# Experts layer: combine weights in two 12-bit parts, selector products of two neighbouring pairs issued together

## What was changed

The combine weights are now cut into two 12-bit parts in place of three bf16 parts. VectorE copies the 32 weights four times side by side (`wts4`), TensorE transposes them as 32-bit values, ScalarE copies the 128 rows rounded to 12 bits, and VectorE replaces row blocks 1 and 3 by the remainder (`low_rows`). So rows 0 to 63 and rows 64 to 127 hold the same two parts, and so does the selector. The selector products of an even step and the next are issued together, one on each half of the rows, behind the even step's gate, up and down products. They have their own semaphore, and they wait for the hidden product of the step just before. The transposes move from step 16 to step 15. GpSimd makes the 32-bit selector once. Some semaphores of the setup are merged.

```diff
-    k.sele = load("sele", [3 * NEXP, PAIRS * P], d["c_sele"], BF16, when=LATE)
+    k.sele = load("sele", [P, PAIRS * P], None, BF16)
+    for r in range(2):
+        LATE.append((k.sele[64 * r:64 * r + 64, :], d["c_sele"][0:2 * NEXP, :]))
...
-        cT = [sb(f"cT{s}", [3 * NEXP, GROUP], BF16) for s in range(2)]
+        cT = [sb(f"cT{s}", [P, GROUP], F32R) for s in range(2)]
+        sele = sb("sele", [P, PAIRS * P], F32R)
...
-                pe.wait_ge(cparts_ready, i + 1)
+                pe.wait_ge(wts_ready, i + 1)
                 for t in range(TILES):
-                    last = nc.tensor.transpose(ps_cT[:, t * P:(t + 1) * P], cparts[:, t, :], k.identb[:])
+                    last = nc.tensor.transpose(ps_ln[:, t * P:(t + 1) * P], wts4[:, t, :], k.ident[:])
...
+                last.then_inc(guc, 1)
+
+            def weights(i, s, p, first):
+
                 if p == 0:
+                    if first:
+                        pe.wait_ge(sele_done, 1)
                     pe.wait_ge(cT_done, i + 1)
-                if p < PAIRS:
-                    pe.wait_ge(hid_done, NP * i + p + 1)
-                    last = nc.tensor.matmul(ps_c[(p + s) % 2][:], k.sele[:, w], cT[s][:], start=True, stop=True)
-                last.then_inc(guc, 1)
+                pe.wait_ge(hid_done, NP * i + (p + 2 if p else 1))
+                for r in range(2):
+                    rows, w = slice(64 * r, 64 * r + 64), slice((p + r) * P, (p + r + 1) * P)
+                    last = nc.tensor.matmul(ps_c[(p + r + s) % 2][:], sele[rows, w], cT[s][rows, :], start=True, stop=True)
+                last.then_inc(spread_done, 1)
...
-                between = {} if last else {0: centre, 1: var, 3: spread, 5: route, 16: turn}
+                between = {} if last else {0: centre, 1: var, 3: spread, 5: route, 15: turn}
                 for p in range(NP):
                     up(i, s, p, first)
                     if p >= LAG:
                         down(i, s, p - LAG)
                     elif not first:
                         down(i - 1, 1 - s, NP + p - LAG)
+                    if p % 2 == 0 and p < PAIRS:
+                        weights(i, s, p, first)
...
+            nc.gpsimd.tensor_copy(sele[:], k.sele[:]).then_inc(sele_done, 1)
...
-                nc.scalar.copy(cT[s][:], ps_cT).then_inc(cT_done, 1)
+                nc.scalar.copy(cT[s][:], ps_ln[:]).then_inc(cT_high, 1)
...
+            def low_rows(i, s):
+
+                dve.wait_ge(cT_high, i + 1)
+                for r in (1, 3):
+                    rows = slice(r * NEXP, (r + 1) * NEXP)
+                    last = nc.vector.tensor_tensor(cT[s][rows, :], ps_ln[rows, :], cT[s][rows, :].bitcast(F32), ALU.subtract)
+                last.then_inc(cT_done, 1)
...
-                part = lambda j: cparts[:, :, j * NEXP:(j + 1) * NEXP]
                 rc.begin()
-                rc.end(nc.vector.tensor_copy(part(0), wts[:]))
-                yield
-                rc.begin()
-                rc.end(nc.vector.tensor_tensor(crest[:], wts[:], part(0), ALU.subtract))
-                yield
-                rc.begin()
-                rc.end(nc.vector.tensor_copy(part(1), crest[:]))
-                yield
-                rc.begin()
-                nc.vector.tensor_tensor(part(2), crest[:], part(1), ALU.subtract).then_inc(cparts_ready, 1)
+                nc.vector.tensor_copy(wts4[:].rearrange("p t (r e) -> p t r e", r=4),
+                                      bc(wts[:].unsqueeze(2), [P, TILES, 4, NEXP])).then_inc(wts_ready, 1)
...
                     dve.wait_ge(gu_done, PAIRS * i + p + 1)
+                    if p % 2 == 0:
+                        dve.wait_ge(spread_done, PAIRS // 2 * i + p // 2 + 1)
...
+                        elif p == 15:
+                            assert next(router, None) is None
+                            low_rows(i + 1, 1 - s)
```

More of the change, by code:

```diff
@@ L185, in setup @@
         rows = lsb("s_rows", [NB, 2 * E])
-        loaded, soon, xin = sem("s_loaded"), sem("s_soon"), sem("x_loaded")
+        loaded, soon = sem("s_loaded"), sem("s_soon")
         k.late, cleared = sem("s_late"), sem("selm_cleared")
         rows_ready, rows_done = sem("mod_rows"), sem("mod_rows_done")
-        silu_done, mod_ready, steps = sem("silu_c_done"), sem("mod_ready"), sem("setup_steps")
-        quant_done, turned, expA = sem("w4_quantised"), sem("w4_turned"), sem("expA_done")
+        act_made, mod_ready, steps = sem("silu_c_then_expA"), sem("mod_ready"), sem("setup_steps")
+        quant_done, turned = sem("w4_quantised"), sem("w4_turned")
         nload, nsoon, k.nlate = (16 * len(l) for l in loads)
@@ L204, in _ @@
             start(sp, 0, SOON, soon)
-            sp.dma_start(k.xT[:, 0:half], d["xT"][:, 0:half]).then_inc(xin, 16)
+            sp.dma_start(k.xT[:, 0:half], d["xT"][:, 0:half]).then_inc(soon, 16)
             sp.wait_ge(cleared, 1)
@@ L219, in _ @@
             start(act, 1, SOON, soon)
-            act.dma_start(k.xT[:, half:], d["xT"][:, half:]).then_inc(xin, 16)
+            act.dma_start(k.xT[:, half:], d["xT"][:, half:]).then_inc(soon, 16)
             act.wait_ge(cleared, 1)
@@ L225, in _ @@
                 last = nc.scalar.activation(silu_c[l][:], cT[l][:], ACT.Silu)
[L226 to L230, removed]
+            last.then_inc(act_made, 1)
+            nc.scalar.activation(k.negA[:], k.alog[:], ACT.Exp).then_inc(act_made, 1)
+            act.wait_ge(soon, nsoon + 32)
         @block.tensor
         def _(pe):
-            pe.wait_ge(silu_done, 1)
+            pe.wait_ge(act_made, 1)
             pe.wait_ge(loaded, nload)
@@ L275, in _ @@
             nc.vector.tensor_scalar(rows[:, E:2 * E], ps_t[0:NB, 2, E:2 * E], 1.0, None, ALU.add).then_inc(rows_done, 1)
-            dve.wait_ge(expA, 1)
+            dve.wait_ge(act_made, 2)
             link(nc.vector.tensor_scalar(k.negA[:], k.negA[:], -1.0, None, ALU.mult))
@@ L1034, in experts @@
         goes8, goes32 = grp("goes8"), full("goes32")
-        cparts = sb("cparts", [P, TILES, 3 * NEXP], BF16)
-        crest = full("crest")
+        wts4 = sb("wts4", [P, TILES, P])
         ps_ln, ps_out = pb("ln"), pb("out")
@@ L1039, in experts @@
         ps_route = ps_ln[:, 0:TILES * NEXP].rearrange("p (t e) -> p t e", e=NEXP)
-        ps_cT = ps_ln[0:3 * NEXP, 0:GROUP // 2].bitcast(BF16)
         ps_col = ps_ln[:, 0:TILES]
         ln = norm_parts(sem, sb, "ln")
-        h_ready, high_done, low_done, whigh_done, wsplit_done, logits, sig_done, cparts_ready, cT_ready, cT_done = (
-            sem(n) for n in ("h", "hhigh", "hlow", "whigh", "wsplit", "logits", "sig", "cparts", "cT", "cTdone"))
+        (h_ready, high_done, low_done, whigh_done, wsplit_done, sele_done, logits, sig_done, wts_ready, cT_ready,
+         cT_high, cT_done, spread_done) = (sem(n) for n in (
+             "h hhigh hlow whigh wsplit sele logits sig wts cT cThigh cTdone spread").split())
         guc, silu_done, gu_done, rsteps, hid_done, hhigh_done, hlow_done, down_done, x_done, steps = (
@@ L1217, in body @@
             def body(i, s, first=False, last=False):
-                between = {} if last else {0: (scale_square,), 1: (deviation,), 4: (shift, high_h), 5: (score_all,), 16: (turn,)}
+                between = {} if last else {0: (scale_square,), 1: (deviation,), 4: (shift, high_h), 5: (score_all,), 15: (turn,)}
                 for p in range(NP):
@@ L1374, in route_all @@
                     pass
+                low_rows(i, s)
                 ch.close()
```

## What the kernel has to compute

```python
scores = sigmoid(xf @ gate_weight.T)
sfc = scores + e_score_correction_bias
...                                     # best 4 of 8 groups, best 6 experts in them
tw = scores[topk_idx]; tw = tw / (tw.sum(-1) + 1e-20) * 2.5
combine[t, topk_idx] = tw               # (tokens, 32)
routed = sum_e combine[:, e] * (silu(xf @ gu_e[:64].T) * (xf @ gu_e[64:].T) @ dn_e.T)
out = routed + silu(xf @ shared_gate.T) * (xf @ shared_up.T) @ shared_down.T
```

## Where the time went without the edit

| what | us |
|---|---|
| time, median of 3 | 2238.49 |
| the profiled execution's own time | 2238.9 |
| its span | 2236.0 |
| TensorE (PE) busy | 1897.8 (85%) |
| VectorE (DVE) busy | 1715.8 (77%) |
| ScalarE (ACT) busy | 1224.8 (55%) |
| GpSimd (POOL) busy | 809.3 (36%) |
| selector product, 256 of 390 ns | 99.9 |

### Its profile

The page is one execution under the profiler, slowest core; times in us unless marked ns, Lnnn a source line. Parts: engine busy times, 40 slices in busy tenths (PEclk is TensorE's granted clock), DMA queues, the critical chain, the costliest instruction groups (busy, mean ns, idle before and its releaser), DMA issues. The chain is left out here.

```text
span 2236.0 us, 42977 instructions
## 1 busy us (share of the span) xinstructions
PE 1897.8 (85%) x13139; PEld 1329.6 (59%) x13139; DVE 1715.8 (77%) x3616; ACT 1224.8 (55%) x2385; POOL 809.3 (36%) x716
## 2 busy tenths in 40 slices
PE   3775999999879999999999988998989985666666
PEld 2443666666557777777777756666666663444343
DVE  5665888888667787787778747788788784898986
ACT  1443666666556766766766635555555643443442
POOL 0332444444345455555555531111121210344443
PEclk9996999999979999999999989999999996787887
DMA  6665222222100000000000000000000000011110
GB/s 216 161 178 141 86 84 84 84 84 84 29 1 1 1 0 0 0 0 0 0 0 0 1 1 1 0 0 0 0 0 0 0 0 19 28 42 38 38 38 24
DMA packets 112785, 81.91 MB, mean 37 GB/s; under 512 B 13960, under 2 KB 105344, under 8 KB 112096
## 3 DMA queue, kind: packets, MB, share of 16 engines
q1 hardware_dynamic: 109000, 75.05, 11.4%
q10 hardware_dynamic: 3736, 6.25, 0.8%
HBM read 49.77 MB, written 27.30 MB: 34 GB/s over the span
## 5 line engine op out<-in xcount | busy, mean ns | idle before, releaser
L1162 POOL TENSOR_TENSOR b_hidlow<-b_hid,b_hidhigh 128x512 fp32r<-128x512 f32 x272 | 350.9, 1290 | 334.6 <-ACT b_hidhigh L1205 334.6
L889 ACT ACTIVATE a_prob<-a_t 128x512 f32<-128x512 f32 x384 | 208.4, 595 | 117.6 <-PE a_t L771 117.6
L1225 ACT ACTIVATE b_act_g<-b_g 128x512 f32<-128x512 f32 x272 | 162.4, 597 | 166.6 <-PE b_c L1118 163.7
L928 DVE TENSOR_REDUCE a_negmax<-a_s 128x4 f32<-128x1024 f32 (+1 forms) x192 | 231.7, 1218 | 24.0 <-PE a_s L750 24.0
L1336 DVE TENSOR_TENSOR b_gu<-b_act_g,b_u 128x512 f32<-128x512 f32 x256 | 174.6, 682 | 90.5 <-ACT b_act_g L1225 90.3
L704 POOL TENSOR_SCALAR_AFFINE_SELECT a_prob<-a_prob 128x512 f32<-128x512 f32 (+1 forms) x192 | 150.3, 814 | 247.0 <-DVE a_mparts L936 244.2
L1205 ACT CAST b_hidhigh<-b_hid 128x512 fp32r<-128x512 f32 x272 | 167.7, 617 | 45.2 <-DVE b_hid L1345 44.2
L1345 DVE TENSOR_TENSOR b_hid<-b_gu,b_c 128x512 f32<-128x512 f32 x256 | 174.3, 681 | 4.2
L1694 POOL TENSOR_TENSOR c_adtu<-upto,c_adt 128x512 f32<-128x512 f32 x64 | 64.7, 1042 | 262.0 <-DVE c_adt L1773 262.0
L1129 PE MATMUL b_out<-b_hidhigh,b_wdhigh 128*128 128x512 f32 x272 | 154.2, 567 | 1.4 <-POOL b_hidlow L1162 1.4
L1529 PE MATMUL c_p<-wconv,c_hpad 128*128 128x256 f32 x512 | 121.5, 387 | 0.0
(11 more groups left out here) (337 smaller groups left out, 4903.0 us busy)
## 6 DMA issues: line engine op xcount, KB each, us to landing
parts_q<-a_partq SPq DMA_DIRECT2D x128, 128.0 KB, 2.3
a_qst<-parts_q SPq DMA_DIRECT2D x128, 128.0 KB
a_kst<-parts_k SPq DMA_DIRECT2D x256, 48.0 KB
parts_k<-a_partk SPq DMA_DIRECT2D x48, 128.0 KB, 2.4
a_kst<-parts_k SPq DMA_DIRECT2D x128, 32.0 KB
d_xg<-xT SPq DMA_DIRECT2D x16, 256.0 KB, 2.3
d_mod<-modrows SPq DMA_DIRECT2D x16, 256.0 KB, 3.1
out<-xT SPq DMA_DIRECT2D x16, 256.0 KB, 2.1
```

The lines of the kernel that those rows point to most:

```text
L889: nc.scalar.activation(out, src, ACT.Exp, scale=float(HD) ** -0.5).then_inc(exp_done, 1)
L928: nc.vector.tensor_reduce(out, src, X, ALU.max, negate=True).then_inc(max_done, 1)
L1162: nc.gpsimd.tensor_tensor(hidp[1][:, slot, :], hid[:, (p + s) % 2, :], hidp[0][:, slot, :].bitcast(F32), ALU.subtract).then_inc(hlow_done, 1)
L1225: nc.scalar.activation(act_g[:, (p + s) % 2, :], ps_g[(p + s) % 2][:], ACT.Silu).then_inc(silu_done, 1)
```

## A guess before measuring

TensorE, never idle, was taken to bound the experts' part. Per group, 0.92 us and an earlier activation stood against 0.8 us waiting and 0.35 us transposes, near zero; the last group saves 1.8 us: 2235 us, 2220 to 2251.

## On the chip

The kernel now needs 1.9% more time.

The kernel with the change takes 2281.38 us (median of four runs) against 2237.99 us before: slower, ratio 1.0191, 95% interval 1.0173 to 1.0209, or 43 us more. The profiled execution took 2281.3 us, its span is 2278.9 us. All of it lies in the experts' part: from its first gate product to its last down product 720.1 us pass, 677.2 us before; what follows takes 921.9 us, 924.0 before.

A forecast was written before the change was run, and what follows sets the result against it.

The forecast's parts named there:

- TensorE bounds the experts' part, and a step is ten products 0.23 us apart: In the experts' part TensorE is never idle; a step, one pair of experts, takes ten matmuls of about 0.23 us.
- If the tiles overlap, each of 8 pairs saves 0.23 us; four pairs outside the selection keep it, 0.92 us a group: Selector products as two 64-row tiles: 1.85 us a group if all overlap; pairs 6 to 12 lose theirs, 0.92 us left.
- The pair waits for the hidden product just before it, which VectorE finishes too late during the selection: 0.8 us a group: Behind the down products: pair ready at 925.7 us, hidden product of step 13 ends at 926.5, so TensorE stands 0.8 us.
- a VectorE that runs without a gap and is slower than TensorE: While the router's steps are interleaved, VectorE has no gap and needs 2.37 us a step against TensorE's 2.29.
- SiLU starts 0.25 us earlier, and that moves VectorE's chain up: The activation no longer waits for the selector, starting some 0.25 us earlier; in the last group VectorE's chain perhaps gains a little.
- 32-bit transposes, perhaps 0.35 us more: Transposes of the combine weights: 32-bit ones in place of 0.39 us of bf16 ones, perhaps 0.35 us more a group.
- The strongest way to the other side: weight loads show and the waits stay, about 2252 us: Selector pairs: tiles don't overlap or their two weight loads show, and waits stay; 0.8 to 1 us a group, about 2252 us.

## Looking back

### Why the prediction was wrong

The change was forecast to come out about even (2235 us, 2220 to 2251); it took 2281.38 us in place of 2237.99. The main cause is that two selector products were tied together: TensorE then waits for VectorE, and the two tiles, standing alone, cost more than two whole-array products. With the 12-bit weights kept but one whole-array product per step at the old place and with the old wait, the kernel took 2227.11 us and a group of 512 tokens 42.09 us; tiles without the waits make that 43.63 us, tiles with them 45.15 us (before: 42.34). So the tiles are 1.54 us and the waits 1.52 us of a group; less the 0.25 us by which single products are quicker than before, that is the 2.81 us by which a group grew.

- *TensorE bounds the experts' part, and a step is ten products 0.23 us apart.* Held: from 680 to 900 us it had no gap before, and the waits and longer distances that the change brought add up, by rows, to 2.9 us a group where the group grew by 2.81.
- *If the tiles overlap, each of 8 pairs saves 0.23 us; four pairs outside the selection keep it, 0.92 us a group.* This step failed. The tiles do overlap: a second pair issued behind the first added 0.24 us. But a lone pair adds 0.64 us, where two bf16 products added 0.48: 0.16 us lost on all 8 pairs, 1.3 us a group, not 0.92 us won. The price was read off the attention, where such pairs follow one another and load their weights during the pair ahead (before the change, the pair at 320.84 us had its weights loaded from 320.74). Here the pair stands between whole-array products: its two weight loads, 0.19 us together, begin only with it, and entering and leaving cost 0.1 us each. With bf16 weights, whose loads take 0.10 us, the pair took 0.32 us to the next product in place of 0.43, with both edges unchanged; two whole-array products in the same place had 0.23 us ahead of them and took 0.46. The Trainium skill, "TensorEngine Tiling (Array Packing)", Key Properties, says that changing the tiling mode, not just the tile, drains TensorE. By that rule each pair pays at both edges, and the trace agrees: the starts lie 0.32 us apart on the way in and 0.34 us behind the way out, in place of 0.23.
- *The pair waits for the hidden product just before it, which VectorE finishes too late during the selection: 0.8 us a group.* That the pair waits there, and because of the selection, was right; the size was too small, and the reason given, a VectorE that runs without a gap and is slower than TensorE, is not what the rows of the change show. TensorE waits at two steps of a group, 0.74 us each: 1.5 us. Without the selection in VectorE's queue the waits were gone and the kernel took 2258.08 us. But in the kernel with the change VectorE stands idle for SiLU just ahead of both late products (0.25 us, then 0.59 us, as the late pair had delayed the gate products behind it). Then one operation of the selection takes 1.38 us, where it takes 0.29 us ahead of the loop. By these rows, an estimate, that operation at 0.29 us would let the hidden product end 1.09 us earlier, and nothing would wait; no run shortened it alone.
- *SiLU starts 0.25 us earlier, and that moves VectorE's chain up.* No gain was seen, and no run takes this apart: SiLU waited 234.9 us in all for TensorE's up products, where it had waited 163.7 us for the selector product.
- *32-bit transposes, perhaps 0.35 us more.* 0.16 us: 0.36 us to the next start in place of 0.20.
- *The strongest way to the other side: weight loads show and the waits stay, about 2252 us.* This is what happened, but its price was put at 0.8 to 1 us a group, and 2.81 us were measured.

Tiles and waits hide each other in part. With the pair kept but on the whole array the kernel took 2265.98 us, 15 us less than the change, though the tiles cost 24 us where nothing waits (1.54 us in some 15.5 groups): TensorE came to the wait earlier and waited longer, 44.54 us a group.

### What to carry to other kernels

A pair of row tiles is cheap where pairs follow one another (a second pair added 0.24 us); alone between whole-array products it pays two edges and an unhidden weight load (here 0.64 us against 0.46 us for two products), so count those before the saving. And when two steps are tied into one issue, look at what the earlier issue must now wait for: if another engine runs late there, even for part of the loop, the joint issue stands on it (here two of eight a group, 0.74 us each). Taking the other half of a change alone is worth a run: the 12-bit weights without pairing took 2227.11 us.

### What the runs showed of the hardware beyond that

A small VectorE operation can be held until a GpSimd operation ends. In the kernel with the change, an operation of the selection on 128 x 128 elements that began at 984.68 us took 1.38 us and ended at 986.06, just behind a GpSimd operation that ran from 984.62 to 985.90; the same operation took 0.29 us where it runs once ahead of the loop. In the kernel before it took 1.15 us and with single products 1.00, and each time it ended 0.15 us behind a GpSimd operation. VectorE's hidden products of 128 x 512 elements, which read the selector product from PSUM, were not held: 0.67 to 0.69 us, beside a GpSimd operation or not.

An operation held like this lies right ahead of both hidden products of a group for which a pair waited. The one shown above is the first, and this is the second (VectorE, GpSimd and TensorE of the kernel with the change):

```profile
989.54 0.69 DVE L1345 TENSOR_TENSOR b_gu<-b_act_g,b_u 128x512 f32<-128x512 f32 x1 [0.59 <-ACT b_act_g L1236]
...
990.09 1.28 POOL L1173 TENSOR_TENSOR b_hidlow<-b_hid,b_hidhigh 128x512 fp32r<-128x512 f32 x1 [1.41 <-ACT b_hidhigh L1216]
990.14 1.38 DVE L1333 SCALAR_TENSOR_TENSOR b_wts<-b_wts,b_tot 128x128 f32<-128x128 f32 x1
...
991.12 0.39 PE L1137 MATMUL b_out<-b_hidlow,b_wdhigh 128*128 128x512 f32 x1
991.44 0.68 DVE L1356 TENSOR_TENSOR b_hid<-b_gu,b_c 128x512 f32<-128x512 f32 x1
...
992.17 0.50 PE L1126 MATMUL b_c<-b_cT,b_sele 64*128 64x512 f32 x2 [0.67 <-DVE b_hid L1356]
```

Without a wait the pair would start at 991.12 + 0.32 = 991.44. With 0.29 us in place of 1.38 the hidden product would end at 992.12 - 1.09 = 991.03, ahead of that: by this estimate the held operation accounts for the whole wait. No run took the hold away by itself. In the kernel before, three held operations (1.11, 1.15 and 1.29 us, ahead of the loop 0.19, 0.29 and 0.29) lie in the 14.25 us between the hidden products of steps 7 and 13. Without the excess VectorE would need 11.5 us there, 1.9 us a step, less than TensorE's 2.29; this too is an estimate.
